# A four-layer transformer and Mamba kernel: the state loop started after the first half of the tokens, second half's in projection and convolution moved into it, C's rows copied to PSUM by ScalarE

## Chip, cores and metric

The kernel runs on one core of a Trainium2 chip. The metric is the device time of one execution in microseconds (us), the median of several runs; lower is better.

## The reference, cut to what is computed

1,024 tokens of width 256 pass four blocks, each followed by residual and layer norm. All in float32.

```
x = norm(x + attention(x))        # 16 heads of 16, scores masked to keys after the query's side, softmax
x = norm(x + ffn(x))              # silu(x Wg) * (x Wu), 2 of each 4 kept by magnitude, then Wd
x = norm(x + mamba(x))            # below
x = norm(x + moe(x))              # 16 experts, top 2, and a shared expert

def mamba(x):
    x, z  = split(x @ in_proj.T)                     # 512 and 512 features
    x_act = silu(causal_conv4(x) + conv_b)
    dt, B, C = split(x_act @ x_proj.T)               # 16, 16 and 16
    dt    = softplus(dt @ dt_proj.T + dt_b)
    for each of 16 states n, over the tokens:
        h = h * exp(dt * A[n]) + dt * B[n] * x_act
        y = y + h * C[n]
    return ((y + x_act * D) * silu(z)) @ out_proj.T
```

## The kernel before

Every engine has its own program, written out in the order in which it runs, and semaphores between them; no scheduler moves anything. The tokens are cut in two halves of 512 (TH). "h" is the half, "tt" one of 8 tiles of 128 tokens, "k" one of KI = 4 blocks of 128 Mamba features. PSUM has eight banks of 128x512 f32.

**Start.** TensorE projects q and k, eight blocks (QK_ORDER; L671), four for each half, with four value tiles (L679) after each half. For each block ScalarE writes q or k twice, in f32 and in bf16 (L1095, L1096), and VectorE makes two bf16 remainders in three instructions (L1312 to L1314), so that three bf16 parts carry the f32 value. SP's queue writes them to `scratch` (L482) and reads them back with heads spread over partitions (L496, six loads for eight heads). Then, for eight phases of (half, four heads), TensorE computes maxima entries (`max_entry`, L709) that VectorE reduces (L1335); GpSimd loads the negated maxima by DMA into `q_st` (L577), and the scores (`score`, L727) wait for that.

**FFN.** Gate and up projections (L822), product on VectorE (L1435), selection of two in four by `keep_two` (L1416 to L1428), down projection (`down`, L832), residual (L1359) and statistics (L1356).

**Mamba, ahead of the loop.** TensorE runs `in_projection(0)` (L848), `down(1)`, `x_projection(0)` (L856), the transposes of the second half (`to_features`, L786), `dt_projection(0, k)` (L868) and `in_projection(1)`. VectorE runs the last `keep_two`, `convolve(0)` (L1455), the second half's residuals, `normalise(1, 1)` (L1374), the row copy (`take_rows`, L1464), `softplus(0)` (L1471 to L1482), `convolve(1)` and then the loop. GpSimd makes dt times x (`times_x`, L605), rstd (L590) and the state's inputs (L616).

**The state loop** has 32 steps, i = 16 h + n. In each:
- ScalarE computes exp(dt * A) into PSUM banks 2 and 3, four times (L1225), and keeps the last states (L1228);
- GpSimd multiplies dt x with B's row (`state_input`, L616), one step ahead, and block 0's states with C's row (`times_c`, L626);
- VectorE runs four scans (L1556) and multiplies blocks 1 to 3 with C, read from PSUM bank 1 (L1563);
- TensorE puts C's row of the step into bank 1 for all partitions (`broadcast_c`, L903) and adds the products up in banks 4 to 7 with an identity matrix (`accumulate`, L917);
- SP's queue loads the rows of B and of C, spread over all partitions, from `bc_rows` (L535, L540).

The products are double-buffered; VectorE's product of step i waits for the accumulation of step i - 2:

```
                if i >= 2:
                    dve.wait_ge(y_acc, i - 1)
```

Second half's dt chain runs inside the first sixteen steps: `x_projection(1)`, `dt_projection(1, k)`, on ScalarE `softplus_exp` (L1170 to L1177) and `softplus_ln` (L1184), on VectorE `late_softplus` (L1488, L1490) and `late_dt` (L1495). After step 16 `gate_y(0)` (L1530, L1534) uses the first half's sums, then follow its out projection (L929), residuals, `early_features` (L939) and router logits (L946), whose maximum VectorE takes after step 30 (L1543). What is listed for an engine after its part of a step stands in its program there and waits there.

## Time and profile before

| | us |
|---|---|
| median of 3 runs | 750.38 |
| lowest, highest | 748.64, 752.11 |
| the profiled execution | 754.87 |
| its span on the core | 753.1 |
| VectorE busy | 529.4 |
| TensorE busy | 625.5 |
| first scan of the state loop, from the span's start | 353.24 |

Times in the rows count from the span's start. A timeline row gives start, duration, engine, line and operation, output<-input, shapes, the count of instructions merged in it, and in brackets the idle time before it with what ended it. An f32 matmul is two instructions in the trace. "PEclk" is the TensorE clock that was granted, 1.00 for 2.4 GHz.

### The profile page before, as it was taken

The page shows a single profiled execution, that of the slowest core. Times are in us where ns is not written, and L with a number is a line of the kernel's source. Part 1 is how long each engine was busy: PE and PEld are TensorE (multiplying, and loading weights), DVE is VectorE, ACT ScalarE, POOL GpSimd, SP SyncE. Part 2 cuts the span into 40 slices and gives each one's busy share as a digit, 9 for nine tenths or more (in the row PEclk, how much of TensorE's full clock was granted, in tenths as well). Part 3 has the DMA queues.
Part 4 walks back from the last instruction along what each step waited for, and adds up shares of the span by engine and source line. Part 5 has one row for each costly group of instructions (what it writes and reads, how often), then busy time and mean ns, then how long its engine had stood idle before and what let it go on. Part 6 is the DMA issues. An engine that isn't in the chain of part 4 may idle for free.

```text
span 753.1 us, 8084 instructions
## 1 busy us (share of the span) xinstructions
PE 625.5 (83%) x2566; PEld 319.4 (42%) x2566; DVE 529.4 (70%) x856; ACT 309.1 (41%) x581; POOL 286.1 (38%) x199
## 2 busy tenths in 40 slices
PE   5868999989998989973878768697878999899960
PEld 2434434434553735520323223243323576577740
DVE  2867878854347579298989899899999758333325
ACT  3214556657322133473455634143344132333323
POOL 1000000020000000055876678787887000677734
PEclk9959999999999999995779889699898899999985
DMA  4999000000300000201221124121231095233324
GB/s 151 197 231 293 2 2 3 2 2 1 104 1 0 1 0 1 54 0 38 80 82 56 57 84 114 56 84 57 84 111 42 10 299 180 78 99 102 105 74 147
DMA packets 24734, 58.06 MB, mean 77 GB/s; under 512 B 3826, under 2 KB 9714, under 8 KB 22386
## 3 DMA queue, kind: packets, MB, share of 16 engines
q1 hardware_dynamic: 19829, 47.21, 21.6%
q0 software_dynamic: 3232, 8.23, 3.6%
q10 hardware_dynamic: 1632, 2.10, 0.9%
q8 instruction: 22, 0.36, 0.2%
q14 instruction: 19, 0.16, 0.1%
HBM read 47.99 MB, written 9.44 MB: 76 GB/s over the span
## 4 chain that ended last, share of the span: by engine, by line
PE 44%; DVE 34%; issue 8%; DMA 5%; ACT 4%; POOL 3%; SPq 1%; DVEq 0%; POOLq 0%; ACTq 0%
DVE arena L1556 13%; PE ps L822 6%; PE ps L1055 5%; PE ps L742 5%; PE ps L917 4%; PE ps L727 4%; DVE arena L1335 4%; DVE arena L1455 4%; PE ps L1073 3%; PE ps L709 3%; PE ps L832 3%; DVE arena L1563 2%; DMA arena<-arena 2%; POOL arena L616 2%; PE ps L975 1%
## 5 line engine op out<-in xcount | busy, mean ns | idle before, releaser
L1556 DVE TENSOR_TENSOR_SCAN arena<-ps,arena 128x512 f32<-128x512 f32 x128 | 149.7, 1231 | 5.1 <-ACT ps L1225 5.0
L616 POOL TENSOR_TENSOR arena<-arena 128x1024 f32<-128x1024 f32 x64 | 150.7, 2377 | 3.7 <-DMA arena<-bc_rows 3.2
L917 PE MATMUL ps<-arena,ident 128*128 128x512 f32 x256 | 144.1, 715 | 6.8 <-DVE arena L1530 5.1
L1225 ACT ACTIVATE ps<-arena 128x512 f32<-128x512 f32 x128 | 88.0, 690 | 134.4 <-DVE arena L1556 134.4
L1112 ACT ACTIVATE arena<-ps 128x512 f32<-128x512 f32 (+1 forms) x152 | 81.7, 577 | 77.6 <-PE ps L730 62.1
L1335 DVE TENSOR_REDUCE arena<-ps 128x1 f32<-128x512 f32 (+3 forms) x152 | 91.4, 655 | 27.9 <-PE ps L712 20.3
L917 PEld LDWEIGHTS ps<-arena,ident 128*128 128x128 f32 x256 | 56.1, 230 | 96.7 <-issue 84.9
L903 PE MATMUL ps<-arena 32*128 32x512 f32 x64 | 40.1, 709 | 40.9 <-DVE arena L1563 40.0
L590 POOL TENSOR_TENSOR rstd<-mv,minus_half 128x4 f32<-128x4 f32 x8 | 8.5, 1066 | 156.1 <-DVE mv L1368 156.1
L709 PE MATMUL ps<-arena 96*128 96x512 bf16 (+3 forms) x192 | 61.8, 358 | 3.9 <-DMA arena<-scratch 3.2
L727 PE MATMUL ps<-arena 99*128 99x512 bf16 (+3 forms) x192 | 58.5, 339 | 7.6 <-DMA arena<-arena 7.3
L577 POOL DMA_DIRECT2D arena<-arena x8 | 4.7, 582 | 157.0 <-DVE arena L1330 157.0
L626 POOL TENSOR_TENSOR arena<-arena 128x512 f32<-128x512 f32 x32 | 37.8, 1180 | 59.8 <-DVE arena L1556 56.7
L822 PE MATMUL ps<-x_feat,arena 128*128 128x512 f32 x128 | 56.6, 593 | 3.1 <-DVE arena L1435 1.9
L1563 DVE TENSOR_TENSOR arena<-arena,ps 128x1536 f32<-128x1536 f32 x31 | 54.4, 1754 | 4.3 <-PE ps L903 3.2
L647 POOL DMA_INDIRECT arena<-x_rows,arena x31 | 30.1, 971 | 42.6 <-DVE arena L1674 33.5
L742 PE MATMUL ps<-arena 128*32 128x512 f32 (+3 forms) x384 | 42.9, 522 | 0.0
L1055 PE MATMUL ps<-arena 128*128 x124 | 42.0, 461 | 0.8 <-ACT arena L1270 0.4
L1746 DVE TENSOR_TENSOR arena<-arena,ps 128x176 f32<-128x176 f32 x31 | 10.5, 338 | 44.9 <-ACT arena L1277 43.6
L709 PEld LDWEIGHTS ps<-arena 96*128 96x128 bf16 x192 | 19.8, 104 | 43.7 <-DVE arena L1335 29.6
L822 PEld LDWEIGHTS ps<-x_feat,arena 128*128 128x128 f32 x128 | 24.0, 190 | 30.7 <-issue 29.0
L654 POOL DMA_INDIRECT results<-arena x31 | 30.5, 985 | 16.9 <-DVE arena L1753 9.9
(190 smaller groups left out, 953.7 us busy)
## 6 DMA issues: line engine op xcount, KB each, us to landing
arena<-bc_rows SPq DMA_DIRECT2D x64, 256.0 KB, 3.4
arena<-in_w_gu SPq DMA_DIRECT2D x4, 1408.0 KB
scratch<-arena SPq DMA_DIRECT2D x8, 384.0 KB, 8.5
arena<-scratch SPq DMA_DIRECT2D x8, 384.0 KB, 9.1
arena<-in_w_dn SPq DMA_DIRECT2D x4, 704.0 KB
arena<-scratch SPq DMA_DIRECT2D x8, 256.0 KB, 9.4
arena<-results SPq DMA_DIRECT2D x4, 512.0 KB, 5.0
x_feat<-in_x_feat ACTq DMA_DIRECT2D x4, 256.0 KB, 5.8
```

Of the source, the lines that this page charges most:

```text
L616: nc.gpsimd.tensor_tensor(dBx[:, i % 2, k:k + 2, :], dtx[:, k:k + 2, h * TH:(h + 1) * TH], b_sb[:, i % 2, :].unsqueeze(1).broadcast_to([P, ...
L709: mm = nc.tensor.matmul(ps[:, bank, c:c + w], q_st[0:KROWS, h, head, (tt % TPH) * P:(tt % TPH + 1) * P], k_st[0:KROWS, half, head, 0:w], s ...
L727: mm = nc.tensor.matmul(ps[:, RB + n % RB, c:c + w], k_st[0:KX, st // TPH, head, (st % TPH) * P:(st % TPH + 1) * P], q_st[0:KX, h, head, T ...
L742: mm = nc.tensor.matmul(ps[VC * j:VC * (j + 1), 6 + phase % 2, TH - w:TH], v_aug[:, st, G * g + j, :], probs[:, r % 3, j, 0:w], start=(st ...
L822: mm = nc.tensor.matmul(ps[:, bank, :], w[:, k, b, :], x_feat[:, k, h * TH:(h + 1) * TH], start=(k == 0), stop=(k == KD - 1))
L917: mm = nc.tensor.matmul(ps[:, 4 + k, :], ident[:, :], hc[:, i % 2, k, :], start=(n == 0), stop=(n == NS - 1))
L1055: mm = nc.tensor.matmul(ps[:, m % 2, 0:2 * EI], slot_xf[:, m % 2, k, :], w_gu[:, bass.ds(expert, 1), k, :], start=(k == 0), stop=(k == KD ...
L1112: nc.scalar.activation(probs[:, r % 3, js[0]:js[-1] + 1, 0:w], ps[:, RB + n % RB, 0:w * len(js)].rearrange("p (j t) -> p j t", t=w), ACT.E ...
L1225: nc.scalar.activation(ps[:, 2 + k % 2, :], dt_[:, k, h * TH:(h + 1) * TH], ACT.Exp, scale=a_neg[:, k, n:n + 1]).then_inc(dA_ready, 1)
L1335: nc.vector.tensor_reduce(nmax[:, half, tt, js[0]:js[-1] + 1], ps[:, n % RB, 0:w * len(js)].rearrange("p (j t) -> p j t", t=w), AX.X, ALU.max,
L1556: nc.vector.tensor_tensor_scan(hs[:, i % 2, k, :], ps[:, 2 + k % 2, :], dBx[:, i % 2, k, :], h_last[:, k, n:n + 1] if h else 0.0, ALU.mult ...
L1563: nc.vector.tensor_tensor(hc[:, i % 2, 1:KI, :], hs[:, i % 2, 1:KI, :], ps[:, 1, :].unsqueeze(1).broadcast_to([P, KI - 1, TH]), ALU.mult). ...
```

## The change

- **The loop's start.** `down(1)` comes after the first half's dt projection. `convolve` runs for the first half only and ahead of the last `keep_two`. The softplus of the first half is spread out; its last part takes dt from PSUM, and the bias of dt comes by a seventeenth row of `w_dt`. Second half's residuals follow it, and `normalise(1, 1)` stands inside step 0. The in projection of the second half's z, and its convolution, leave the passage ahead.
- **Second half in the loop.** `late_x` before step 0's accumulation (banks 4 to 7); `late_conv(k)` in steps 1 to 4, four matmuls with diagonal weight matrices `taps` that GpSimd makes; ScalarE takes them out in steps 3 to 6, applies one Silu of 128x2048 in step 7, takes the rows in step 8 and runs the late exponentials in steps 9 to 12; z in steps 13 to 16, its Silu after the loop. `late_softplus` and `late_dt` stand between second and third scan of steps 10 to 13 and 14. `times_x(1)` moves from step 12 to 14, the loads of the shared experts' weights from step 16 to 18.
- **C.** No broadcast on TensorE. ScalarE copies C's row from SBUF to bank 1 between third and fourth exp of each step.
- **Early features and logits** come one step earlier on TensorE and their maximum one step later on VectorE.
- **The kernel's start.** One f32 copy of q and k less; VectorE makes the remainders in two instructions straight from PSUM, ScalarE the second part. Rows are loaded for four heads at a time (48 loads for 24). The second half's writes and loads wait until the first phase's maxima have been loaded. Value tiles 4 to 7 are projected just ahead of the first score.

The core of the diff:

```diff
@@ sync @@
+            sp.wait_ge(nmax_loaded[0], DMA)
+            for i in range(2 * KD, len(QK_ORDER)):
+                write_part(i)
+            for phase in range(NG, len(PHASES)):
+                load_rows(phase)
...
+            def spread_c(i):
...
                 if i >= 2:
                     sp.wait_ge(pmul_done, i - 1)
+                    sp.wait_ge(c_ready, i - 1)
                 sp.dma_start(c_sb[i % 2], bc_rows[h, NS + n:NS + n + 1, :].broadcast_to([P, TH])).then_inc(c_loaded[i % 2], DMA)
...
+            for i in range(2, NH * NS):
+                if i == NS + 2:
+                    sp.wait_ge(dt_done, NH * KI)
+                    sp.dma_start(ws_gu[:, :, :, :], a["ws_gu"]).then_inc(ld_shared, DMA)
...
+                spread_b(i)
+                spread_c(i)
+                if i == 10:
                     write_rows(1)
@@ gpsimd @@
+            pool.wait_ge(pv_done, first_round(len(PHASES)))
...
+                nc.gpsimd.tensor_tensor(taps[:, k, :, :], ident[:, :].unsqueeze(1).broadcast_to([P, TAPS, P]),
...
             times_x(0)
             state_input(0)
+            inverse_deviation(1, 1)
...
-                if i == 12:
+                if i == NS - 2:
                     times_x(1)
@@ tensor @@
+            def late_conv(k):
+
+                pe.wait_ge(xin_ready, KI + k + 1)
+                if k == 0:
+                    pe.wait_ge(taps_ready, KI)
+                    pe.wait_ge(dt_done, KI)
+                else:
+                    pe.wait_ge(conv_done, KI + k)
+                for tap in range(TAPS):
+                    mm = nc.tensor.matmul(ps[:, 0, :], taps[:, k, tap, :], x_in[:, k, TH + tap:TH + tap + TH],
...
-            in_projection(0)
-            down(1)
-            pe.wait_ge(y_ready, 2 * NT)
+            first_projection()
             x_projection(0)
-            to_features(1, 1)
             for k in range(KI):
                 dt_projection(0, k)
-            in_projection(1)
...
+            down(1)
+            to_features(1, 1)
+            late_x()
...
             for i in range(NH * NS):
-                broadcast_c(i)
-                if i == 0:
+                if i == 8:
                     x_projection(1)
-                if 0 <= i - 3 < KI:
-                    dt_projection(1, i - 3)
+                if 0 <= i - 9 < KI:
+                    dt_projection(1, i - 9)
+                if 0 <= i - 13 < KI:
+                    late_z(i - 13)
                 if i:
                     accumulate(i - 1)
+                if 0 <= i - 1 < KI:
+                    late_conv(i - 1)
@@ scalar @@
+            def spread_c(i):
+
+                act.wait_ge(c_loaded[i % 2], (i // 2 + 1) * DMA)
+                if i:
+                    act.wait_ge(cmul_done, i)
+                nc.scalar.activation(ps[:, 1, :], c_sb[i % 2], ACT.Copy).then_inc(c_ready, 1)
...
+                    if k == 2:
+                        spread_c(i)
+                    if KI * i + k in LATE_X:
+                        take_late_x(LATE_X.index(KI * i + k))
+                if i == 0:
+                    features(1, 1)
+                if 0 <= i - 3 < KI:
+                    take_conv(i - 3)
+                if i == 7:
+                    act.wait_ge(conv_done, NH * KI)
+                    nc.scalar.activation(xa[:, :, TH:T], xa[:, :, TH:T], ACT.Silu).then_inc(xa_ready, KI)
...
@@ vector @@
-            keep_two(NH * FB // GS - 1)
-            convolve(0)
-            down_residual(1)
-            normalise(1, 1)
-            take_rows(0)
-            softplus(0)
-            convolve(1)
...
+            convolve()
             keep_two(NH * FB // GS - 1)
+            dve.wait_ge(kept_ready, NH * FB)
+            for k in range(KI + 1):
+                if k < KI:
+                    softplus_w(k)
+                if k:
+                    softplus_d(k - 1)
+            down_residual(TPH)
+            for k in range(KI):
+                softplus_first(k)
+            for k in range(KI):
+                softplus_last(k)
+            for tt in range(TPH + 1, NT):
+                down_residual(tt)
+            statistics(1, 1)
```

**Where instructions move.** VectorE, before, ahead of the state loop: normalising (L1374), row copy (L1464), softplus (L1471 to L1482), the second convolution (L1455), first scans (L1556) and product with C (L1563).

```order
L1374 TENSOR_SCALAR x_tok<-y_tok,mv,rstd 128x256 x4
L1464 COPY arena<-ps 48x512
L1471 TENSOR_SCALAR arena<-arena 128x512 x4
L1474 SCALAR_TENSOR_TENSOR arena<-arena 128x512 x4
L1478 TENSOR_TENSOR arena<-arena 128x512 x4
L1482 TENSOR_TENSOR arena<-arena 128x512 x4
L1455 SCALAR_TENSOR_TENSOR arena<-arena,cols 128x512 x12
L1518 TENSOR_SCALAR arena<-arena 128x64
L1556 SCALAR_TENSOR_TENSOR arena<-ps,arena 128x512 x4
L1563 TENSOR_TENSOR arena<-arena,ps 128x1536
```

VectorE now, at the same place; L1613 and L1619 end the softplus, L1503 and L1500 are residual and statistics of one tile, L1707 the scans, L1518 the normalising and L1720 the product with C.

```order
L1613 SCALAR_TENSOR_TENSOR arena<-ps,arena 128x512 x4
L1619 TENSOR_TENSOR arena<-arena 128x512 x4
L1503 TENSOR_TENSOR y_tok<-ps,x_tok 128x256
L1500 BN_STATS stats<-y_tok 128x6
...
L1510 BN_AGGR mv<-stats 128x2 x4
L1512 TENSOR_SCALAR mv<-mv 128x4
L1707 SCALAR_TENSOR_TENSOR arena<-ps,arena 128x512 x4
L1518 TENSOR_SCALAR x_tok<-y_tok,mv,rstd 128x256 x4
L1720 TENSOR_TENSOR arena<-arena,ps 128x1536
```

Between softplus and scans three tiles' residuals stand where the twelve convolution instructions stood, and the normalising has gone behind the first four scans.

TensorE before, from the end of the passage into the loop: in projection of the second half (L848), C's broadcast (L903), x projection (L856), accumulations (L917), dt projection (L868).

```order
L848 MATMUL ps<-x_feat,arena 128x512 x16
L903 MATMUL ps<-arena 128x512
L856 MATMUL ps<-arena 48x512 x4
L903 MATMUL ps<-arena 128x512
L917 MATMUL ps<-arena,ident 128x512 x4
...
L903 MATMUL ps<-arena 128x512
L868 MATMUL ps<-arena 128x512
L917 MATMUL ps<-arena,ident 128x512 x4
```

TensorE now: dt projection (L945), down projection of the second half (L880), transposes (L830), the x half of its in projection (L888), accumulations (L985) and convolutions (L925).

```order
L945 MATMUL ps<-arena 128x512 x4
L880 MATMUL ps<-arena 128x256 x32
L830 MATMUL ps<-ident,x_tok 128x128 x8
L888 MATMUL ps<-x_feat,arena 128x512 x8
L985 MATMUL ps<-arena,ident 128x512 x4
L925 MATMUL ps<-arena 128x512 x4
L985 MATMUL ps<-arena,ident 128x512 x4
```

C's broadcasts are gone, and after each of the first four accumulations stand four matmuls of a convolution.

## Rows read from the trace of the kernel before

**Rows 1.** The page: busy time, share of the span and instructions of each engine.

```profile
PE 625.5 (83%) x2566; PEld 319.4 (42%) x2566; DVE 529.4 (70%) x856; ACT 309.1 (41%) x581; POOL 286.1 (38%) x199
```

**Rows 2.** One stretch: length, busy PE, PEld, DVE, ACT, POOL, PEclk, DMA share, GB/s.

```profile
353.20:470.80 117.60, 89.60 (x158) 32.29 (x158) 111.33 (x93) 60.15 (x103) 90.20 (x49) 0.81 0.25 78
```

**Rows 3.** Timeline of VectorE ahead of the state loop.

```profile
281.63 1.76 DVE L1416 TENSOR_TENSOR arena<-arena 128x1536 bf16<-128x1536 f32 x1 [0.70 <-ACT arena L1129]
...
290.50 9.03 DVE L1455 SCALAR_TENSOR_TENSOR arena<-arena,cols 128x512 f32<-128x512 f32 x12
...
327.02 4.64 DVE L1482 TENSOR_TENSOR arena<-arena 128x512 f32<-128x512 f32 x4
331.58 18.89 DVE L1455 SCALAR_TENSOR_TENSOR arena<-arena,cols 128x512 f32<-128x512 f32 x12
...
353.24 4.57 DVE L1556 TENSOR_TENSOR_SCAN arena<-ps,arena 128x512 f32<-128x512 f32 x4 [2.67 <-ACT ps L1225]
```

**Rows 4.** Timeline of ScalarE, the same stretch.

```profile
312.30 1.02 ACT L1120 ACTIVATE x_feat<-ps 128x1024 f32<-128x1024 f32 x1 [12.11 <-PE ps L786]
...
325.36 2.19 ACT L1184 ACTIVATE arena<-arena 128x512 f32<-128x512 f32 x4
...
351.15 1.28 ACT L1225 ACT_TABLE_LOAD   x1
352.45 1.30 ACT L1225 ACTIVATE ps<-arena 128x512 f32<-128x512 f32 x2
```

**Rows 5.** Timeline of TensorE, the same stretch.

```profile
280.99 10.57 PE L848 MATMUL ps<-x_feat,arena 128*128 128x512 f32 x24 [1.56 <-DVE arena L1435]
...
299.92 7.17 PE L832 MATMUL ps<-arena 128*128 128x256 f32 x32 [1.46 <-DVE y_tok L1359]
307.61 3.63 PE L856 MATMUL ps<-arena 128*48 128x512 f32 x8 [0.52 <-DVE y_tok L1359]
```

**Rows 6.** Timeline of GpSimd, the same stretch.

```profile
327.79 6.67 POOL L605 TENSOR_TENSOR arena<-arena 128x512 f32<-128x512 f32 x4 [17.91 <-DVE arena L1482]
334.54 10.92 POOL L616 TENSOR_TENSOR arena<-arena 128x1024 f32<-128x1024 f32 x4
```

**Rows 7.** Timeline of VectorE in the state loop: waits, and one plain step.

```profile
392.94 1.75 DVE L1563 TENSOR_TENSOR arena<-arena,ps 128x1536 f32<-128x1536 f32 x1 [3.23 <-PE ps L903]
...
430.09 4.57 DVE L1556 TENSOR_TENSOR_SCAN arena<-ps,arena 128x512 f32<-128x512 f32 x4 [2.35 <-ACT ps L1225]
...
458.28 4.56 DVE L1556 TENSOR_TENSOR_SCAN arena<-ps,arena 128x512 f32<-128x512 f32 x4
...
464.55 4.56 DVE L1556 TENSOR_TENSOR_SCAN arena<-ps,arena 128x512 f32<-128x512 f32 x4
...
480.63 1.41 DVE L1530 SCALAR_TENSOR_TENSOR arena<-arena,cols,ps 128x512 f32<-128x512 f32 x2 [3.24 <-PE ps L917]
...
588.16 0.23 DVE L1543 TENSOR_REDUCE arena<-ps 128x4 f32<-128x64 f32 x1 [3.38 <-PE ps L946]
```

**Rows 8.** Timeline of TensorE in the state loop: one accumulation each.

```profile
385.19 6.61 PE L917 MATMUL ps<-arena,ident 128*128 128x512 f32 x8
...
453.21 3.70 PE L917 MATMUL ps<-arena,ident 128*128 128x512 f32 x8
...
473.90 6.63 PE L917 MATMUL ps<-arena,ident 128*128 128x512 f32 x8 [1.77 <-POOL arena L626]
```

**Rows 9.** Timelines of SP's queue, TensorE and GpSimd in the first 51 us.

```profile
21.99 7.41 SPq L496 DMA_DIRECT2D arena<-scratch  x12
...
34.09 0.22 PE L709 MATMUL ps<-arena 96*128 96x128 bf16 x1 [3.20 <-DMA arena<-scratch]
...
50.47 0.61 PE L727 MATMUL ps<-arena 99*128 99x512 bf16 x1 [5.31 <-DMA arena<-arena]
...
44.28 0.80 POOL L577 DMA_DIRECT2D arena<-arena  x1 [41.71 <-DVE arena L1330]
```

**Rows 10.** Timeline of SP's queue: the load of B's row for step 16.

```profile
460.46 0.34 SPq L535 DMA_DIRECT2D arena<-bc_rows  x1
```

485 lines of the change are left out of this document (276 added, 209 removed).

## The prediction

> **What bounds the kernel now.** Read the busy line first, then the stretch of the Mamba layer's first half, then each engine's instructions in order of time. TensorE is busy 625.5 of 753.1 us and VectorE 529.4 [rows 1], but that is a mean over stages. From 353.2 to 470.8, the first sixteen steps of the state loop, VectorE is busy 111.33 of 117.60 us and TensorE has slack, at a granted clock of 0.81 [rows 2]. So the loop is VectorE's: four scans of 4.56 us together and the product with C, a start-to-start of 6.27 us, 458.28 to 464.55 [rows 7].
>
> Ahead of the loop stands the passage that the change rebuilds. In VectorE's rows [rows 3] the reader is to see one chain: the last 2:4 selection from 281.63, first half's convolution 290.50 to 299.5, row copy and softplus up to 331.66, then **second half's convolution, 18.89 us for 12 instructions**, and only 2.67 us later the first scan at 353.24. The same 12 instructions took 9.03 us the first time. They are long the second time while GpSimd runs its products [rows 6].
>
> **Start of the state loop.** Step by step, from durations only:
> - At 280.9 VectorE ends the last gate product. The changed order convolves first (9.03, to 290.1) and then does the selection (290.50 - 281.63 = 8.9, so to 299.1) [rows 3]. ScalarE's Silu follows each convolved block.
> - TensorE ends the first half's eight in-projections at 291.56 [rows 5], then projects x (3.63, to 295.2). ScalarE copies the rows (0.65), and the dt projection (3.7, like x's) ends at 299.6. The down projection of the second half now comes after it, 3.5 us a tile, half of 7.17 [rows 5].
> - ScalarE may write its scratch only when the selection is through, 299.1: Abs and Exp of four blocks, 0.55 us each as four Ln took 2.19, with a table load of 1.28, to 304.8; another load and four Ln, to 308.3 [rows 4].
> - VectorE: last block's softplus steps to 307.2, one residual with its statistics, under 1 us, to 308.1, four instructions that take dt from PSUM (0.65 to 0.75 each; 9.03 / 12 is 0.75) to 310.8, four last additions, 4.64 as before [rows 3], to 315.4.
> - GpSimd: products with x from 311.5, 6.67 us, and the first input of the state, 10.92 / 4 = 2.7 us, so 320.9 [rows 6]. Meanwhile VectorE does three residuals; the last tile's down projection waits for a residual of 316 and ends at 319.5, so VectorE is free at 321.1.
>
> First scan at **321.1 instead of 353.24: -32.1 us.** The two bounds (GpSimd 320.9, VectorE 321.1) fall together, so one of them going away would win nothing. The hand-over of times_x is the least sure: 318 to 325.
>
> **What then enters the loop.**
> - Step 0: normalising the second half stands between scan and product (1.4 us), and ScalarE takes the features (1.02 [rows 4]) before the next decay: 9.1 us instead of 6.3, **+2.8**.
> - Steps 1 to 6, TensorE. Second half's x in projection is 16 of the 24 + 8 f32 passes seen, 0.44 us each (10.57 / 24 [rows 5]): 7.05 us. Each convolution is 8 passes, 3.5 us, next to an accumulation of 3.70 us at the upper clock [rows 8]. 7.2 us of TensorE against 6.27 of VectorE, in four steps, and VectorE's product may run only one accumulation ahead: +4.2 us by stepping it through. TensorE is idle for some 7 us before (319.5 to 327), and after such a gap it runs at the lower level first (6.61 for what is else 3.70 [rows 8]): **+7** taken; ends 4 and 14.
> - Step 7: ScalarE's Silu of 128x2048 and its two table loads. No such width is in the trace; four 128x512 took 2.19, 128x1024 took 1.02 [rows 4], so 1.9 to 2.2, I take 2.1. 3.1 (last decay in the step, C's copy ahead of it) + 1.28 + 2.1 + 1.28 + 0.69 = 8.5, less 6.27: **+2.2**. A load costs 1.28 and nothing more: it began at 351.15, and the next activation stood at 352.45 [rows 4].
>   The Trainium skill (ScalarE: Activation LUTs, "What ACT_TABLE_LOAD costs") adds a drain of about 1.38 us to every switch. By that rule step 7 would pay 2.8 us more, and the trace does not show it.
> - C's copy by ScalarE: 0.7 us a step (as a decay) in an engine that is busy some half of the time. Between the third and fourth decay it ends 3.1 us into the step, before the fourth scan needs it at 3.4: 0. If its cover (0.3 us) is gone, it costs up to 0.3 us a step, 9 us over the loop. C's DMA is issued after the step-before-last, some 6 us early.
> - Late exponentials (2.6 us on ScalarE in steps 9 to 12): +0.2. Late softplus on VectorE is now always beside GpSimd: +0.8. Its 3.21 us of last additions are the same.
>
> **What goes inside the loop.** The row copy (0.6) and a wait of 3.23 us for TensorE's C broadcast behind slow accumulations [rows 7, 8]: **-3.8**. The Ln tables stalled 2.35 us [rows 7]; now the late softplus lies in the same step and 0.8 is left: **-1.5**. The wait at 480.63, 3.24 us, came from an accumulation at 473.90 that waited for GpSimd and then ran slow [rows 7, 8]; GpSimd had waited for B, issued at 460.46 behind the shared experts' weights in SP's queue [rows 10]; these now go two steps later, where the gate work hides B's delay. GpSimd's four products with x, 6.67 us at most [rows 6], also move two steps later and eat its lead of about a step before the gate, so I count **-3.2**, with 0 as the other end. The logits go a step earlier and their use a step later: the 3.38 us wait goes [rows 7], **-3.4**. At the end a gate Silu and one more table pair are hidden behind 5 us of gate work.
>
> Loop and its start: -32.1 + 2.8 + 7 + 2.2 + 0.2 + 0.8 - 3.8 - 1.5 - 3.2 - 3.4 = **-31.0 us**.
>
> **The first 50 us**, which the few words of the title leave out. Part splitting on VectorE is two instructions a block instead of three; rows are loaded by four heads, and second half's transfers wait until the first maxima have landed. Before the first maximum the rows landed at 34.09 [rows 9]; I step VectorE free at 31.5 and half the bytes landed at 31. Then the maxima's DMA took 6.2 us (44.28 to 50.47 [rows 9]) beside the big loads of the second half; with half of these ahead it lands in 4 to 6, and four value projections (3.6 us, 7.2 at the lower clock) now fill the gap. So 1.5 to 6 us are won, or up to 2 lost if 48 loads instead of 24, each 0.62 us of SP's queue (7.41 / 12 [rows 9]), hold phase 1. I take **-3**. The taps for the convolution (GpSimd, 4 x 1.3 us, at 192) lie beside a TensorE-bound stage: 0.
>
> **Sum: -34.0.** The profiled execution has 754.87 us (span 753.1 and 1.8 around it), so 720.9 on its scale. The shown runs have a median of 750.38, 4.5 lower; on that scale **716.4 us**.
>
> **Rivals.**
> 1. TensorE stays behind longer. For: clock 0.81 in the loop, and the C broadcast that filled it (1.1 us a step) goes. Against: its lag keeps it busy, and busy stretches in the trace return to 3.70 us. With 14 instead of 7, and GpSimd's moved products costing back the 3.2: gain 34 - 10.2 = 23.8, **726.6 us**.
> 2. The start gives more: the maxima land in 4 us (-6 instead of -3) and TensorE is at its upper level in step 1 (4.2 instead of 7): gain 39.8, **710.6 us**.
> 3. The front turns: value projections at the lower clock after the maxima and 48 issues make phase 1 late, +2 instead of -3, and C's copy costs its 0.15 us in 32 steps: gain 24, **726 us**.
> 4. **Slower: TensorE becomes the bound.** Its work from step 1 to gate is 7.05 + 16 x 3.70 + 14.5 (taps) + 3.6 + 3.7 + 7 = 95 us at the upper clock, VectorE has some 130. If the clock stays at its lower level, 1.2 of 2.4 GHz, this is 190, 60 more than VectorE's, against 31 won: **about 780 us**. It decides below 95 / 130 = 0.73 of the full clock, and turns slower at 95 / 161 = 0.59. Rows show 0.81 there [rows 2], so it needs a fall. The Trainium skill (TensorE: Matmul & The Clock Gate, "HAM oscillation — how this bites in real kernels") tells of kernels whose waits put the array back to its lower state in every round. Here the trace shows both levels within the loop, 3.70 and 6.61.
> 5. The change does not do what it says: the first scan still waits for second half's residuals and statistics. At 321 that wait is already in; if it grew to where the old convolution stood, the gain would be the front's and some waits: about 748 us.
>
> **How the numbers follow.** Forecast (711 to 721): 0.58. Rival 1: 0.16. Rival 2 and beyond: 0.14. Rival 3: 0.07. Rival 4: 0.03. Rival 5: 0.02. The ends of the unknown costs together reach 706 (everything at its good end) and 739; down to 706 and up to 728 some 0.8 is held. A measurement of this kernel tells about 0.5%, 3.8 us, from no change: faster by more than that 0.95, within 0.02, slower 0.03.
>
> **What would show it.** First scan near 321 us of span (right: 318 to 325); step 0 of 9 us; steps 3 to 6 at 7.2 us with VectorE's product waiting for accumulation; a wait of 2 us at the step after the wide Silu; no wait at the gate and at the logits; first maximum at 31 and first score before 49. Wrong would be: first scan beyond 330, waits for ScalarE's copy of C in most steps, accumulations of 6.6 us throughout, or GpSimd holding scan after scan.

## The result, and the profile after

The changed kernel takes **724.48 us** (median of 4 runs, 722.90 to 725.94) beside 751.25 us of the kernel before (748.64 to 754.88): a ratio of 0.964, 95% interval 0.959 to 0.969. It is faster, by 23 to 31 us. The profiled execution has 723.47 us and a span of 721.7. First the page's busy line, which answers to [rows 1]:

```profile
PE 592.9 (82%) x2534; PEld 313.7 (43%) x2534; DVE 521.3 (72%) x834; ACT 325.7 (45%) x612; POOL 292.8 (41%) x204
```

The two traces differ by 31.4 us. To place it, read in both traces where the first scan of a step starts, and take the difference stage by stage (S0 is the start of step 0's first scan, and S16 that of the step in which the gate stands; us):

| stage | before | after | difference | forecast |
|---|---|---|---|---|
| start to GpSimd's rstd of attention's second half | 222.14 | 212.46 | -9.7 | -3 |
| from there to the first scan, S0 | 131.10 | 99.42 | -31.7 | -32.1 |
| S0 to S16 | 117.57 | 133.30 | +15.7 | +7.7 |
| S16 to S17, with the gate | 16.90 | 13.96 | -2.9 | -3.2 |
| S17 to the end | 265.39 | 262.56 | -2.8 | -3.4 |

Three stages came out as forecast. The start of the kernel gave 6.7 us more, the loop's first half 8.0 us less. The last row of the passage and the first steps, in VectorE's timeline (start, length, line, operation, idle before it and its releaser):

```profile
309.47 0.43 DVE L1500 BATCH_NORM_STATS2 stats<-y_tok 128x6 f32<-128x256 f32 x1
309.94 0.38 DVE L1510 BATCH_NORM_AGGREGATE mv<-stats 128x2 f32<-128x6 f32 x4
310.35 1.61 DVE L1512 TENSOR_SCALAR mv<-mv 128x4 f32<-128x4 f32 x1
311.88 4.55 DVE L1707 TENSOR_TENSOR_SCAN arena<-ps,arena 128x512 f32<-128x512 f32 x4
316.35 7.40 DVE L1518 TENSOR_SCALAR x_tok<-y_tok,mv,rstd 128x256 f32<-128x256 f32 x4
323.68 1.74 DVE L1720 TENSOR_TENSOR arena<-arena,ps 128x1536 f32<-128x1536 f32 x1
326.24 4.57 DVE L1707 TENSOR_TENSOR_SCAN arena<-ps,arena 128x512 f32<-128x512 f32 x4 [0.82 <-ACT ps L1330]
...
338.56 1.75 DVE L1720 TENSOR_TENSOR arena<-arena,ps 128x1536 f32<-128x1536 f32 x1 [1.48 <-PE ps L985]
...
366.03 1.75 DVE L1720 TENSOR_TENSOR arena<-arena,ps 128x1536 f32<-128x1536 f32 x1 [0.64 <-PE ps L985]
...
388.66 2.33 DVE L1707 TENSOR_TENSOR_SCAN arena<-ps,arena 128x512 f32<-128x512 f32 x2
390.91 0.78 DVE L1625 SCALAR_TENSOR_TENSOR arena<-arena 128x512 f32<-128x512 f32 x1
391.72 2.72 DVE L1627 TENSOR_TENSOR arena<-arena 128x512 f32<-128x512 f32 x1
...
430.23 4.72 DVE L1633 TENSOR_TENSOR arena<-arena 128x512 f32<-128x512 f32 x4
```

The reader is to see no wait at 316 or at 391: the time is *inside* the instructions. Four normalisations take 7.40 us, and one subtraction 2.72. GpSimd's timeline beside them:

```profile
313.16 4.64 POOL L643 TENSOR_TENSOR arena<-arena 128x1024 f32<-128x1024 f32 x2
317.76 1.14 POOL L653 TENSOR_TENSOR arena<-arena 128x512 f32<-128x512 f32 x1
318.87 4.73 POOL L643 TENSOR_TENSOR arena<-arena 128x1024 f32<-128x1024 f32 x2
...
390.05 1.09 POOL L653 TENSOR_TENSOR arena<-arena 128x512 f32<-128x512 f32 x1 [0.37 <-DVE arena L1707]
391.14 2.75 POOL L643 TENSOR_TENSOR arena<-arena 128x1024 f32<-128x1024 f32 x1
```

The subtraction that starts at 391.72 ends at 394.44, 0.55 us after the product that GpSimd began at 391.14 and ended at 393.89. The instruction ahead of it, at 390.91, also ends 0.55 us after the GpSimd instruction beside it (391.14), but that one was nearly over, so it took only 0.78 us. That is the theory of the experiments: **a VectorE instruction that works from SBUF alone, as these do, gets going only when the GpSimd instruction that began ahead of it has ended, so it can cost up to one whole GpSimd instruction more, 2.35 us for a product.**

Step 7 as ScalarE has it, the two table loads around the wide Silu:

```profile
370.78 1.28 ACT L1345 ACT_TABLE_LOAD   x1
372.08 1.91 ACT L1345 ACTIVATE arena<-arena 128x2048 f32<-128x2048 f32 x1
374.01 1.28 ACT L1330 ACT_TABLE_LOAD   x1
375.30 1.30 ACT L1330 ACTIVATE ps<-arena,cols 128x512 f32<-128x512 f32 x2
```

The last decay ahead of the load began at 370.10, the load 0.68 us later, and each next instruction 0.01 to 0.02 us behind the one before it: a load costs its 1.28 us.

### The profile page after: what moved, and what is told of

Same layout as the page of the kernel before. It is cut to its first block, busy times and chain, and to the rows that moved or that the text cites. A ratio compares the mean times of both kernels' runs of the same rounds, so it can differ in the third digit from the quotient of the medians.

```text
span 721.7 us, 8140 instructions
## 1 busy us (share of the span) xinstructions
PE 592.9 (82%) x2534; PEld 313.7 (43%) x2534; DVE 521.3 (72%) x834; ACT 325.7 (45%) x612; POOL 292.8 (41%) x204
## 4 chain that ended last, share of the span: by engine, by line
PE 45%; DVE 34%; issue 10%; ACT 5%; POOL 3%; DMA 2%; DVEq 0%; POOLq 0%; SPq 0%; ACTq 0%
DVE arena L1707 15%; PE ps L870 6%; PE ps L1126 5%; PE ps L786 5%; DVE arena L1479 4%; PE ps L771 4%; PE ps L1144 4%; PE ps L753 3%; PE ps L880 3%; PE ps L985 2%; PE ps L704 2%; PE ps L1046 1%; DVE x_tok L1518 1%; PE ps L888 1%; POOL arena L643 1%
## 5 line engine op out<-in xcount | busy, mean ns | idle before, releaser
L985 PE MATMUL ps<-arena,ident 128*128 128x512 f32 x256 | 135.5, 671 | 51.8 <-DVE arena L1720 39.0
L1707 DVE TENSOR_TENSOR_SCAN arena<-ps,arena 128x512 f32<-128x512 f32 x128 | 150.2, 1232 | 2.9 <-ACT ps L1330 2.9
L1330 ACT ACTIVATE ps<-arena,cols 128x512 f32<-128x512 f32 x128 | 87.7, 688 | 111.2 <-DVE arena L1707 111.2
L985 PEld LDWEIGHTS ps<-arena,ident 128*128 128x128 f32 x256 | 51.8, 212 | 129.5 <-issue 56.7
L753 PE MATMUL ps<-arena 96*128 96x512 bf16 (+3 forms) x192 | 59.4, 346 | 4.6 <-DVE arena L1479 4.3
L870 PE MATMUL ps<-x_feat,arena 128*128 128x512 f32 x128 | 56.6, 594 | 3.2 <-DVE arena L1579 1.9
L1720 DVE TENSOR_TENSOR arena<-arena,ps 128x1536 f32<-128x1536 f32 x31 | 54.4, 1754 | 4.9 <-PE ps L985 4.0
L771 PE MATMUL ps<-arena 99*128 99x512 bf16 (+3 forms) x192 | 56.7, 330 | 1.1 <-DVE arena L1447 0.9
L1126 PE MATMUL ps<-arena 128*128 x124 | 43.5, 474 | 0.4 <-ACT arena L1389 0.4
L888 PE MATMUL ps<-x_feat,arena 128*128 128x512 f32 x64 | 32.7, 661 | 6.6 <-ACT arena L1246 2.6
```

The costliest lines, as they stand in the source:

```text
L753: mm = nc.tensor.matmul(ps[:, bank, c:c + w], q_st[0:KROWS, h, head, (tt % TPH) * P:(tt % TPH + 1) * P], k_st[0:KROWS, half, head, 0:w], s ...
L771: mm = nc.tensor.matmul(ps[:, RB + n % RB, c:c + w], k_st[0:KX, st // TPH, head, (st % TPH) * P:(st % TPH + 1) * P], q_st[0:KX, h, head, T ...
L870: mm = nc.tensor.matmul(ps[:, bank, :], w[:, k, b, :], x_feat[:, k, h * TH:(h + 1) * TH], start=(k == 0), stop=(k == KD - 1))
L985: mm = nc.tensor.matmul(ps[:, 4 + k, :], ident[:, :], hc[:, i % 2, k, :], start=(n == 0), stop=(n == NS - 1))
L1126: mm = nc.tensor.matmul(ps[:, m % 2, 0:2 * EI], slot_xf[:, m % 2, k, :], w_gu[:, bass.ds(expert, 1), k, :], start=(k == 0), stop=(k == KD ...
L1330: nc.scalar.activation(ps[:, 2 + k % 2, :], dt_[:, k, h * TH:(h + 1) * TH], ACT.Exp, scale=a_neg[:, k, n:n + 1]).then_inc(dA_ready, 1)
```

## The experiments

The profiled executions of all kernels are compared by step, since their start, up to GpSimd's rstd of attention's second half, varies by 2 to 5 us from execution to execution (experiments 10 and 12). Where a median and a ratio are given, the ratio is to the kernel before, measured with that experiment.

**1. GpSimd keeps still while VectorE normalises.**

```diff
             for i in range(NH * NS):
+                if i == 0:
+                    pool.wait_ge(norm_ready, 2 * NT)
                 if i + 1 < NH * NS:
                     state_input(i + 1)
```

> Changed kernel, but GpSimd waits for the normalisation of the second half before it forms the state's second input (its product stands 4.7 us later). Theory (VectorE's normalisation in step 0 is held by GpSimd's long products, 7.40 us instead of 1.4): the four instructions take 1.4 to 1.5 us, the second step's scan begins near 321.5 instead of 326.24, and all later steps move with it: 718 to 719.5 us profiled, 4 to 5.5 less than the changed kernel's 723.5. Rival (the features copied by ScalarE, or TensorE's transposes, set the second step): it begins at 325 to 326 as before and the time stays within 1 us. Other rival (the later product becomes the wait): second step at 327 or later, 1 to 3 us slower.

716.42 us, ratio 0.9566 (0.9499 to 0.9632), span 714.2. VectorE:

```profile
311.18 4.55 DVE L1709 TENSOR_TENSOR_SCAN arena<-ps,arena 128x512 f32<-128x512 f32 x4
315.66 1.35 DVE L1520 TENSOR_SCALAR x_tok<-y_tok,mv,rstd 128x256 f32<-128x256 f32 x4
316.93 1.74 DVE L1722 TENSOR_TENSOR arena<-arena,ps 128x1536 f32<-128x1536 f32 x1
319.87 1.22 DVE L1709 TENSOR_TENSOR_SCAN arena<-ps,arena 128x512 f32<-128x512 f32 x1 [1.20 <-ACT ps L1332]
```

1.35 us for 7.40, and step 0 is 8.69 us instead of 14.36. Nothing of the 5.7 us is given back, though GpSimd's product starts 5.9 us after S0 (at 317.09) instead of 1.3, and S1 to S7 is 40.86 us for 41.46. The profiled execution took 716.0 us where 718 to 719.5 had been expected: more was won than forecast, since the later product costs nothing and this start ran 0.7 us shorter. The theory is confirmed and both rivals are refuted.

**2. The same normalisation in another form.**

```diff
+                    if (layer, h) == (1, 1):
+                        nc.vector.scalar_tensor_tensor(out=x_tok[:, tt, :], in0=y_tok[:, tt, :], scalar=mv[:, tt, 0:1],
+                                                       in1=rstd[:, tt:tt + 1].broadcast_to([P, D]),
+                                                       op0=ALU.subtract, op1=ALU.mult).then_inc(norm_ready, 1)
+                        continue
                     nc.vector.tensor_scalar(x_tok[:, tt, :], y_tok[:, tt, :], mv[:, tt, 0:1], rstd[:, tt:tt + 1],
                                             ALU.subtract, ALU.mult).then_inc(norm_ready, 1)
```

> Changed kernel; the same four normalisations in step 0 are written as SCALAR_TENSOR_TENSOR (mean as the scalar, rstd broadcast as second input) instead of TENSOR_SCALAR; GpSimd's order stays. Theory (a TENSOR_SCALAR waits for a whole GpSimd instruction, while a SCALAR_TENSOR_TENSOR runs beside it at up to twice its time, as 0.75 became 1.57 in the old convolution): 1.7 to 3.3 us for the four instead of 7.40, second step's scan at 321.5 to 323, 719 to 720.5 us profiled. Rival (any VectorE instruction that reads SBUF alone is held, whatever its form): 7 us again, time as the changed kernel's within 1 us.

723.27 us, and the four took 7.93 us. The theory as I wrote it was wrong on the form: the rival holds, and neither of these two forms escapes.

**3. The late softplus in another form.**

```diff
-                nc.vector.tensor_tensor(dt_[:, k, t], dt_[:, k, t], late_e[k % 2], ALU.subtract).then_inc(sp_d_used, 1)
+                nc.vector.scalar_tensor_tensor(out=dt_[:, k, t], in0=dt_[:, k, t], scalar=0.0, in1=late_e[k % 2],
+                                               op0=ALU.add, op1=ALU.subtract).then_inc(sp_d_used, 1)
...
-                    nc.vector.tensor_tensor(dt_[:, k, TH:T], dt_[:, k, TH:T], late_w[:, k, :], ALU.add).then_inc(dt_done, 1)
+                    nc.vector.scalar_tensor_tensor(out=dt_[:, k, TH:T], in0=dt_[:, k, TH:T], scalar=0.0, in1=late_w[:, k, :],
+                                                   op0=ALU.add, op1=ALU.add).then_inc(dt_done, 1)
```

> Changed kernel; the four subtractions of the late softplus (steps 10 to 13) and the four last additions (step 14) are SCALAR_TENSOR_TENSOR instead of TENSOR_TENSOR, same sums. Theory (TENSOR_TENSOR with two SBUF inputs is held for a whole GpSimd instruction): the subtraction takes 0.8 to 1.5 us instead of 2.72, the last additions 3 to 5 instead of 4.72; steps 10 to 13 are 7.8 to 8.5 us instead of 9.8, together 5 to 8 us less: 716 to 718.5 us profiled. Rival (ScalarE, busy with the late exponentials, is what makes these steps long): steps stay at 9.5 or more with waits for ScalarE, time within 1.5 us of 723.5.

722.86 us. Two instructions of one form now stand in a row:

```profile
390.51 0.77 DVE L1625 SCALAR_TENSOR_TENSOR arena<-arena 128x512 f32<-128x512 f32 x1
391.32 2.72 DVE L1627 SCALAR_TENSOR_TENSOR arena<-arena 128x512 f32<-128x512 f32 x1
```

The first meets GpSimd at the end of its short product, the second just behind the start of a long one. The four last additions took 4.72 us in either form. Between these two forms, position decides. Both the stated theory and its rival (ScalarE) failed: no wait for ScalarE appeared, and the steps stayed at 9.7 to 9.9 us.

The Trainium skill (SBUF — State Buffer, "Who interferes with whom") says what this is: VectorE's second pair of SBUF ports is GpSimd's, a VectorE instruction with two SBUF inputs or in a two-port mode contends for it, of the two-port modes it says "Whoever issues first gets the shared pair for the whole instruction", and the order of issue, not the shape, decides who blocks. Runs 1 to 3 agree, with 1.35 against 7.40 and 0.77 against 2.72 us.

**4. The new start alone**, in the kernel before (QK split, four-head loads, deferral and value tiles as in the change's first 50 us; no other line).

```diff
-            write_parts(0)
-            write_parts(1)
+            write_part(0)
+            write_part(1)
             load_rows(0)
...
+            sp.wait_ge(nmax_loaded[0], DMA)
```

> Kernel before with the new first 50 us alone (parts split in two instructions, rows loaded by four heads, second half's transfers held until the first maxima have landed, value tiles 4 to 7 projected in the gap); Mamba layer as before. Theory (the front gave 9.7 us, what the two traces show at GpSimd's rstd of attention's second half): profiled 745.2 us, 9.7 less than 754.9, ratio to before 0.987 (0.984 to 0.990). Rival (the front gives the 3 us of the prediction, the rest of the 9.7 comes from elsewhere): 751 to 752, ratio 0.996. First score at 47.2 us of span, TensorE's granted clock 1.00 from 45 to 55 us in the first case, below 0.8 in the second.

742.83 us beside 747.79; ratio 0.9925 (0.9892 to 0.9958), so 3 to 8 us. Its profiled span is 743.8, 9.3 less than 753.1, with a granted clock of 1.00 from 45 to 55 us and the rstd at 211.81. The result lies between theory and rival: the traced 9.7 us is real for that pair of executions, the median gain is nearer 5.6 (0.0075 of 750). From the first scan on it takes 400.9 us, before 399.9.

**5. GpSimd yields at three places**: as in 1, and

```diff
                 for k in (0, 2):
                     if i >= 2:
                         pool.wait_ge(scanned, KI * (i - 2) + k + 2)
+                    if k == 0 and 12 <= i < 12 + KI:
+                        pool.wait_ge(sp_d_used, i - 11)
...
                 if i == NS - 2:
+                    pool.wait_ge(dt_done, NH * KI)
                     times_x(1)
```

> Changed kernel; GpSimd keeps still at three places while VectorE works from SBUF alone: it forms the state's second input after the normalisation (as in the first experiment), the first half of inputs 12 to 15 after the late softplus of that step, and the products with x after all last additions of dt. Theory (a VectorE instruction with SBUF inputs alone waits for the end of GpSimd's, 2.35 us a product, whatever its form; GpSimd has idle time of 2.9 us in those steps): second step at 320, subtractions 0.69 instead of 2.72 in four steps (steps 10 to 13 at 7.7 to 7.9 us instead of 9.8), last additions 2.8 to 3.6 instead of 4.72. Sum 7.5 + 8 + 1.5 = 17: profiled span 703 to 706, 705 to 708 us profiled, ratio to before 0.942 to 0.947. Rival (the product with x or an input of the state then comes late and is waited for at the gate or in the scans): 3 to 8 of the 17 are given back, 709 to 714 us.

710.13 us (704.78 to 711.91), ratio 0.9458 (0.9414 to 0.9501). The ratio is inside what was expected; the profiled execution, span 707.5 and 709.34 us, is slower than the 703 to 706 and 705 to 708 that were expected. VectorE:

```profile
407.74 0.96 DVE L1630 SCALAR_TENSOR_TENSOR arena<-arena 128x512 f32<-128x512 f32 x1
408.73 0.69 DVE L1632 TENSOR_TENSOR arena<-arena 128x512 f32<-128x512 f32 x1
...
414.68 2.34 DVE L1712 TENSOR_TENSOR_SCAN arena<-ps,arena 128x512 f32<-128x512 f32 x2 [1.22 <-ACT ps L1335]
416.93 2.58 DVE L1638 TENSOR_TENSOR arena<-arena 128x512 f32<-128x512 f32 x4
...
440.07 5.48 DVE L1690 TENSOR_TENSOR arena<-arena 128x512 f32<-128x512 f32 x2
```

The subtraction takes 0.69, the last additions 2.58. S0 to S16 is 118.14 us, 15.2 less. Two things then came to light: the Ln tables, hidden so far, cost 1.22 us again, and the gate's last two products meet GpSimd's input 18 (it had waited for B) and take 5.48 us instead of 1.28. S16 to S17 is 15.75, 1.8 more than in the changed kernel. So part of the rival was right, by the same mechanism at another place.

**6. One tap less in TensorE's convolution.**

```diff
-                for tap in range(TAPS):
+                for tap in range(1, TAPS):
                     mm = nc.tensor.matmul(ps[:, 0, :], taps[:, k, tap, :], x_in[:, k, TH + tap:TH + tap + TH],
-                                          start=(tap == 0), stop=(tap == TAPS - 1))
+                                          start=(tap == 1), stop=(tap == TAPS - 1))
```

> Changed kernel without the first of the four taps in TensorE's convolution of the second half (left out: that tap's share of the result). Two of eight passes go, 0.86 us a step. Theory (steps 2 to 6 are TensorE's: 6.87 us of passes against 6.27 of VectorE's): steps 3 to 6 at 6.27 us without a wait for TensorE's accumulation, the wait of 1.48 us in step 2 shorter or gone; 2.5 to 4 us less than 723.5: 719.5 to 721. Rival (the 0.63 us waits are ScalarE's evacuation of the convolution or of C): steps stay at 6.7 to 6.87, time within 1 us.

718.85 us. The product with C of three steps:

```profile
336.55 1.75 DVE L1720 TENSOR_TENSOR arena<-arena,ps 128x1536 f32<-128x1536 f32 x1 [1.63 <-PE ps L985]
...
342.82 1.75 DVE L1720 TENSOR_TENSOR arena<-arena,ps 128x1536 f32<-128x1536 f32 x1
...
349.08 1.75 DVE L1720 TENSOR_TENSOR arena<-arena,ps 128x1536 f32<-128x1536 f32 x1
```

Steps 3 to 6 are 6.26 us without a wait: the 0.63 us are TensorE's. The wait of step 2 stays (1.63), so it comes from TensorE's lag behind the in projection, not from the convolution's length. S1 to S7 is 39.32 for 41.46, 2.1 us less, a little under the 2.5 to 4 expected. Another 2.3 us of the span lie ahead of the first scan. They are not the edit's: 2.15 of them stand already at the rstd (210.31 for 212.46), as in two other traces of this start (experiment 10). The 1.3 us behind S7 I can't explain by this edit.

**7. C's copy, 8 of 512 columns.**

```diff
-                nc.scalar.activation(ps[:, 1, :], c_sb[i % 2], ACT.Copy).then_inc(c_ready, 1)
+                nc.scalar.activation(ps[:, 1, 0:8], c_sb[i % 2][:, 0:8], ACT.Copy).then_inc(c_ready, 1)
```

> Changed kernel; ScalarE copies 8 of the 512 columns of C's rows in each step (left out: the rest of C, so the state's output is not the reference's), 0.2 us instead of 0.7. Theory (the copy is covered between the third and fourth decay): all plain steps stay at 6.27 and 7.29 us, only the wait after the wide Silu in step 7 (2.08 us) shrinks by 0.5; total 0 to 0.7 us less. Rival (the copy costs 0.15 to 0.3 us in each of 32 steps): 5 to 9 us less, 714 to 718.

723.19 us. S1 to S7 is 41.55 us (41.46 with the copy), step 7 is 8.41 (8.42). Of C's copy, 504 of 512 columns cost nothing, not even in step 7, where 0.5 us had been expected. Nor does the whole copy cost anything where a step can be compared: steps 1, 8 and 9 are 6.27 us each in the changed kernel, as a plain step was before, when ScalarE copied nothing.

**8. The kernel before, profiled again.**

> The kernel before, profiled once more. Its single runs lie between 745.9 and 756.0 us and the profiled one at 754.87. Theory (what varies is the first 75 us: how long TensorE stays at its lower level behind the wait for the first maxima): a run of 746 to 750 us has the first state scan 4 to 8 us earlier than 353.24, with a granted clock above 0.50 from 45 to 55 us of span, and equal lengths from the first scan to the end (399.9 us within 0.5). Rival (the variation is spread over the state loop): first scan within 1 us of 353.24 and the stretch behind it shorter by 4 or more.

755.8 us: it fell on the course of the first profile (rstd at 222.14, first scan at 353.21), so it could not answer the question. Experiment 12 answers it in part.

**9. No deferral.**

```diff
-            sp.wait_ge(nmax_loaded[0], DMA)
             for i in range(2 * KD, len(QK_ORDER)):
```

> Changed kernel, but SP does not hold the second half's writes and loads until the first maxima have landed. Theory (the front's gain rests on the maxima's DMA not standing behind these loads): first score at 48.5 us of span or later instead of 47.2, TensorE's granted clock from 45 to 55 us below 1.00, GpSimd's rstd of attention's second half 2 to 6 us later than 212.5, time 2 to 6 us above the changed kernel (724.5): 726 to 730. Rival (the order of the transfers does not matter, four-head loads and shorter splitting give it all): first score within 0.5 us of 47.2, time within 2 us of 724.5.

722.51 us, ratio 0.9628 (0.9585 to 0.9671); first score at 47.02, clock 1.00 from 45 to 55, rstd at 212.18. The rival holds: the deferral shows no gain here.

**10. Value tiles 4 to 7 ahead of the maxima.**

```diff
             for i in range(2 * KD, len(QK_ORDER)):
                 project_qk(i)
+            for tt in range(TPH, NT):
+                project_v(tt)
...
                 if n == 0:
-                    for tt in range(TPH, NT):
-                        project_v(tt)
                     pe.wait_ge(v_taken, NT)
```

> Changed kernel, but value tiles 4 to 7 are projected ahead of the first maxima, not in the gap before the first scores. Theory (the projections keep TensorE at work in the gap, so it is at its upper level right behind it): TensorE idle for some 3 us before the first score, granted clock from 45 to 55 us at 0.6 to 0.8 instead of 1.00, GpSimd's rstd of attention's second half 2 to 4 us later than 212.5, time 2 to 4 us more: 726.5 to 728.5. Rival (the scores wait for these tiles, as the changed kernel's profile says of the one at 47.23): first score 1 to 2.5 us earlier and the time 1 to 2.5 us less: 722 to 723.5.

721.77 us, ratio 0.9634 (0.9590 to 0.9678), not to be told from the changed kernel's by the runs (VectorE's taking of the tiles moves with them). TensorE's first score:

```profile
43.97 0.59 PE L773 MATMUL ps<-arena 99*128 99x512 bf16 x1 [1.51 <-DMA arena<-arena]
```

It comes 3.3 us earlier than at 47.23 (there behind VectorE taking the last value tile), at the lower level of the clock (0.83 granted from 45 to 55 instead of 1.00), and the rstd is at 210.49 instead of 212.46. These 2 us can't be put down to the order of the value tiles, for the changed kernel's own start takes two courses. In the traces of experiments 1, 3, 4, 5, 9 and 11 the rstd stands at 211.5 to 212.2; in those of 2, 6 and 7, with the gap filled, at 210.17 to 210.45, as here. What differs is the clock granted ahead of the first score. From 35 to 45 us, first the changed kernel, then experiment 7 (length, busy PE, PEld, DVE, ACT, POOL, granted clock, DMA share, GB/s):

```profile
35.00:45.00 10.00, 9.56 (x47) 6.12 (x46) 8.00 (x19) 0.00 (x0) 0.80 (x1) 0.58 0.44 90
35.00:45.00 10.00, 8.59 (x48) 5.60 (x46) 7.98 (x20) 0.00 (x0) 0.80 (x1) 0.83 0.48 117
```

Against those three, the first score is 1.0 to 1.4 us earlier here (44.95 to 45.35 there), and the low clock behind it takes that back: by the rstd there is nothing left of it. Whether the gap is filled makes no difference that these runs can show.

**11. Experiment 5 with the gate and the statistics treated alike.**

```diff
+                if i == NS + 2:
+                    pool.wait_ge(ym_ready, KI)
                 for k in (0, 2):
...
-            statistics(1, 1)
             def gate_y(h):
...
+                    if k == 1 and i == 0:
+                        statistics(1, 1)
```

> Version of the fifth experiment with two more of the same kind: GpSimd forms input 18 only when VectorE has multiplied all four gates (the last two took 5.48 us beside it instead of 1.4), and the statistics of the second half's residuals are taken between scans 2 and 3 of step 0, where GpSimd waits, not beside its first input of the state (1.61 us instead of 0.23 for the one instruction). Theory: gate step 4 us shorter (S16 to S17 11.7 instead of 15.75), first scan 1.3 us earlier; profiled span 707.5 - 5.4 = 702.1 (701 to 703.5), 703 to 705.5 us profiled, ratio to before 0.935 to 0.943. Rival (input 18, made later, is waited for by step 18): 1 to 3 of the 4 us come back as waits for GpSimd in step 18, 705.5 to 708.

**704.58 us**, ratio 0.9394 (0.9361 to 0.9426), span 702.7, all as expected: it beats both kernels. VectorE:

```profile
311.47 0.17 DVE L1519 TENSOR_SCALAR mv<-mv 128x4 f32<-128x4 f32 x1
...
438.51 1.28 DVE L1691 TENSOR_TENSOR arena<-arena 128x512 f32<-128x512 f32 x2
439.72 4.80 DVE L1713 TENSOR_TENSOR_SCAN arena<-ps,arena 128x512 f32<-128x512 f32 x4
```

0.17 us for 1.61, 1.28 for 5.48; S16 (428.17) to S17 is 11.55 us, and step 18 starts 7.29 us after S17 with no wait for GpSimd. Against the changed kernel's 721.7 the 19.0 us are: ahead of S0 3.0 (about 1 of it the start's variation), step 0 5.2, S10 to S14 6.9, S14 to S16 2.1, gate 2.4, and 0.6 given back elsewhere.

**12. The kernel before, GpSimd waiting for the convolution.**

```diff
+            pool.wait_ge(conv_done, NH * KI)
             times_x(0)
```

> Kernel before; GpSimd starts its products with x only when VectorE's second convolution is through. Theory (that convolution took 18.89 us instead of 9.03 only by taking turns with GpSimd): convolution 9.0 us, products with x 4.7 to 5.0 from 340.6, first input of the state at 348, first scan near 348 instead of 353.24: 5 us less, ratio to before 0.993; so the changed kernel's 32 us are not to be had by turns alone. Rival (VectorE's convolution is long for another reason, as its one source in SBUF that ScalarE writes): it stays above 15 us, first scan at 358 or later, 5 us or more slower.

743.37 us, ratio 0.9893 (0.9842 to 0.9945), so 4 to 12 us less. VectorE:

```profile
285.50 9.03 DVE L1456 SCALAR_TENSOR_TENSOR arena<-arena,cols 128x512 f32<-128x512 f32 x12
...
322.01 2.50 DVE L1483 TENSOR_TENSOR arena<-arena 128x512 f32<-128x512 f32 x4
324.43 9.03 DVE L1456 SCALAR_TENSOR_TENSOR arena<-arena,cols 128x512 f32<-128x512 f32 x12
...
340.92 4.64 DVE L1557 TENSOR_TENSOR_SCAN arena<-ps,arena 128x512 f32<-128x512 f32 x4 [7.35 <-POOL arena L616]
```

9.03 us for 18.89 [rows 3], and the last additions 2.50 for 4.64, which I had not foreseen. From the first convolution to the first scan it is 55.42 us, before 353.24 - 290.50 = 62.74: 7.3 less, where 5 had been expected. One line thus gives some 7 of the 32 us that the rebuilt passage gives. The first scan here waits 7.35 us for GpSimd, so this wait alone does not give the rest.

This kernel's start is the one of the kernel before, yet its rstd stands at 217.15, 5.0 us ahead of 222.14. Four stretches of its span:

```profile
55.00:65.00 10.00, 8.51 (x82) 4.78 (x79) 8.87 (x22) 4.32 (x8) 0.59 (x1) 0.99 0.98 238
65.00:75.00 10.00, 9.14 (x82) 4.55 (x83) 8.05 (x19) 4.85 (x9) 0.55 (x1) 1.00 0.78 324
95.00:105.00 10.00, 10.00 (x93) 4.51 (x91) 7.61 (x14) 7.00 (x14) 0.55 (x1) 1.00 0.01 3
160.00:170.00 10.00, 9.76 (x91) 4.22 (x83) 1.69 (x5) 7.76 (x16) 5.09 (x2) 1.00 0.01 3
```

and the same four in the profile of before:

```profile
55.00:65.00 10.00, 8.92 (x81) 4.99 (x78) 8.75 (x22) 4.36 (x8) 0.59 (x1) 0.92 1.01 229
65.00:75.00 10.00, 9.05 (x68) 4.01 (x69) 6.22 (x13) 3.77 (x7) 0.55 (x1) 0.83 0.84 349
95.00:105.00 10.00, 8.62 (x68) 3.96 (x68) 6.61 (x14) 4.62 (x9) 0.55 (x1) 0.83 0.01 3
160.00:170.00 10.00, 7.64 (x58) 2.75 (x56) 2.41 (x8) 4.48 (x11) 5.09 (x2) 0.83 0.01 3
```

The 5.0 us come in three parts, one at each fall of the clock that this execution does not have. TensorE's 13th score stands at the same time in both (62.08 here, 61.94 before), the 25th 1.9 us earlier here (73.37 for 75.28), the 61st 3.5 (98.47 for 101.94), the 151st 5.0 (161.67 for 166.66). At the first of the three, the wait for the second maxima was 2.04 us there (65.95) and 1.44 here (65.50), and the clock dropped behind the one and not behind the other. In the changed kernel that wait is gone, and both of the first two stretches have 1.00. The question of experiment 8 is thus answered in part: the variation seen lies ahead of the loop, but in the first 170 us, not in the first 75. Only this one trace of the old start has the shorter course.

## Why the prediction was right, and where its steps were not

**The passage** was right to 0.4 us: -31.7 against -32.1. The sum of durations, each engine stepped through, held, to 2 us; that it came to 0.4 is luck. The last additions ended at 304.87 us, which with the 9.7 us of the start is 314.6 for a forecast 315.4, and the last residual began at 309.01, in the same way 318.7, where the forecast has the last down projection end at 319.5: 0.8 early. Behind it the statistics of four numbers took 1.61 us beside GpSimd instead of 0.17 (experiment 11), a term that the sum does not have. GpSimd's first input was through at 309.6, in the same way 319.3 for 320.9, so the two bounds did not fall together: VectorE's was the later one. S0 came at 311.9, outside the 318 to 325 named as its test, for one reason: the start had moved everything 9.7 us forward, not 3.

**Step 0** was priced at 9.1 us and took 14.36. The failed step is "normalising the second half stands between scan and product (1.4 us)". 1.35 is what experiment 1 shows with GpSimd still; beside it the four took 7.40. The prediction had the mechanism in its own rows, 18.89 against 9.03 in [rows 3], and did not ask of each SBUF instruction that it placed in the loop what GpSimd would be doing.

**The late softplus** is the same error, larger: "Late softplus on VectorE is now always beside GpSimd: +0.8" and -1.5 for the Ln tables were to make the four steps 0.7 us shorter than before. They are 3.9 longer. Before, the four softplus stood in steps 5 to 8 and the stall in step 9 (VectorE in the profile of before, steps 5 and 6):

```profile
394.62 0.68 DVE L1488 SCALAR_TENSOR_TENSOR arena<-arena 128x512 f32<-128x512 f32 x1
395.33 0.69 DVE L1490 TENSOR_TENSOR arena<-arena 128x512 f32<-128x512 f32 x1
...
402.21 1.75 DVE L1488 SCALAR_TENSOR_TENSOR arena<-arena 128x512 f32<-128x512 f32 x1
403.99 0.69 DVE L1490 TENSOR_TENSOR arena<-arena 128x512 f32<-128x512 f32 x1
```

Over plain steps of 6.27 us, and without the wait of 3.23, these five steps (385.16 to 430.09) were 10.4 us longer: 7.9 for the softplus and 2.4 for the stall. Now S10 to S14 is 39.33 us, 14.3 over four plain steps, and there is no wait in it. The stall went whole, 0.9 better than taken; the softplus costs 6.3 more, priced at 0.8. Each subtraction is released by the very scan that releases GpSimd's product, so it met it at its start in all four steps (2.72 or 2.73 us). Experiment 5 brought it to 0.69 us. "Its 3.21 us of last additions are the same" was 4.72: +1.5.

**Steps 1 to 6, TensorE behind:** +7 forecast, +3.9 measured (S1 to S7, 41.46 for 37.6). The mechanism was right (experiment 6), and the size of the steady part nearly so, 6.87 us of TensorE for 7.2. Too large was the catching up: the in projection ran 9.37 us, but the first accumulation behind it (334.82) took 3.60, the upper level already.

**Step 7** 8.42 us: +2.15 for +2.2. The Silu took 1.91 us. By the Trainium skill's drain (ScalarE: Activation LUTs, "What ACT_TABLE_LOAD costs") it would have been 11.2, an estimate (8.42 and twice 1.38); the trace does not agree.

**C's copy:** 0, as taken (experiment 7). **Row copy and C broadcast:** -3.8 taken and measured (the wait of 3.23 us is gone, and step 1, 6.87 us before with the row copy in it, is 6.27). **Gate and logits:** -2.9 and -2.8 for -3.2 and -3.4.

**The start:** -3 forecast, -9.7 in the pair of traces. The first maximum came at 31.78 and the first score at 47.23 (31 and below 49 were named). Up to there the step was right in size: the first score is 3.2 us earlier than at 50.47, and the maxima's DMA was issued 3.0 us earlier (41.31 for 44.28). What the step left out came behind it, where none of its rows lay. At the 13th score the gain is 4.6 us (57.31 for 61.94), at the 25th 8.1 (67.14 for 75.28), since the second wait and the low clock behind it go too, and at the 61st 9.7 (92.25 for 101.94), since the clock does not fall there either, as it did before between 95 and 105 us. Experiment 12 has the old start without these falls, so part of this gain hangs on which course an execution takes. For the two parts that the step named as causes no gain shows: none for the deferral (9), none for the filled gap (10). What is left is the shorter splitting and the loads by four heads; they were not tried singly, so the cause of the start's gain stays open.

**The scale.** The sum of -34.0 stood against a traced -31.4: a miss of 2.6 us, in which +6.7 of the start and -8.0 of the loop cancel in part. On the medians the miss is 8.1 (716.4 for 724.48), and the time lies outside the 711 to 721 to which the prediction gave 0.58, if inside the 706 to 728 to which it gave 0.8. Of the other 5.5 us, 4.5 are the step "4.5 lower; on that scale 716.4": it took the profiled execution's excess for one that the changed kernel would have too. The rest is that the changed kernel's profile stands 1.0 below its median (723.47 and 724.48) and not above. Experiment 12 shows an execution of the old start 5.0 us shorter. The excess most likely belonged to the old start and went with it; that all of it did is argued from one execution, not shown, and the new start has two courses of its own, 2 us apart (experiment 10).

Of the rivals, the first and the third (726.6 and 726 us) came nearest in time, and both causes were wrong: TensorE lagged less than taken, the start gained and C's copy cost nothing. The second came true in both its effects, the start by more than its 6 us and steps 1 to 6 by 3.9 for its 4.2, and still its 710.6 us was 13.9 too low: the instructions held by GpSimd, which stood in no rival, cost more than was priced: 5.3 us in step 0, 5.5 in steps 10 to 13 and 1.5 in step 14.

## What to carry to other kernels

Before you move VectorE work that reads SBUF alone into a stretch of long GpSimd products, add up to one whole GpSimd instruction to each piece, or let GpSimd wait for it where it has idle time (four such waits and one moved block won 18 to 19 us here). Scans and products with one operand in PSUM need no such care: in the changed kernel's first sixteen steps a scan took 1.20 us both beside GpSimd and without it, and the product with C 1.75 throughout. When a profiled execution is longer than the median, find the stretch that is longer, and profile a second execution, before carrying the excess over to the changed kernel.
